# Mixer stage: the image projection in three steps, and two kinds of PSUM reads moved between scan and multiply

## The diff under test

Three things are moved; no arithmetic is added or dropped. The residual additions go from behind the multiplies of steps 4 and 6 to between scan and multiply of steps 5 and 7. The four instructions that split the projected rows of B and C into three bfloat16 parts go from the end of step 19 to between scan and multiply of step 20 (in the warm-up, which has no scans, to slot 20). The 12 matmuls of the image projection are issued 4, 4 and 4 in steps 14, 15 and 16, in place of 6 and 6 in steps 14 and 15.

```diff
@@ VectorE
             def pre_b(i, w, q, b):
-                if i == 19:
-                    dve.wait_ge(pp_made, use(w, "XP") + 1)
-                    dve.tensor_copy(bc[b][0:32, :], pp[64:96, 0:C]).then_inc(d_bc, 1)
...
-                    dve.tensor_tensor(bc[b][64:96, :], rest[32:64, :], bc[b][32:64, :], ALU.subtract).then_inc(d_bc, 1)
+                if i == 20 and isinstance(w, int) and w < 0:
+                    split_rows(w, q, b)
...
+            def split_rows(w, q, b):
+
+                dve.wait_ge(pp_made, use(w, "XP") + 1)
+                dve.tensor_copy(bc[b][0:32, :], pp[64:96, 0:C]).then_inc(d_bc, 1)
+                dve.wait_ge(d_bc, q * 4 + 1)
+                dve.tensor_tensor(rest[32:64, :], pp[64:96, 0:C], bc[b][0:32, :], ALU.subtract).then_inc(pp_read, 1)
+                dve.wait_ge(pp_read, use(w, "XP") + 1)
+                dve.tensor_copy(bc[b][32:64, :], rest[32:64, :]).then_inc(d_bc, 2)
+                dve.wait_ge(d_bc, q * 4 + 3)
+                dve.tensor_tensor(bc[b][64:96, :], rest[32:64, :], bc[b][32:64, :], ALU.subtract).then_inc(d_bc, 1)
@@ VectorE, step
                 if i == NS:
                     gated(q, b, 0)
+                if i in (5, 7) and not first(q):
+                    residual(q - 1, (i - 5) // 2, q, f"OUT{(i - 5) // 2}")
+                if i == 20 and more:
+                    split_rows(q, q + 1, 1 - b)
                 dve.wait_ge(d_scan, at + (i + 1))
                 dve.wait_ge(t_c, at + (i + 1))
                 dve.tensor_tensor(cell[:], cell[:], pc[:, 0:C].unsqueeze(1).to_broadcast([P, 2, C]), ALU.mult)\
                     .then_inc(d_hc, 1)
-                if i in (4, 6) and not first(q):
-                    residual(q - 1, (i - 4) // 2, q, f"OUT{(i - 4) // 2}")
@@ TensorE
             def pre_a(i, w, q):
-                if i in (14, 15):
-                    a = i - 14
-                    if a == 0:
+                if i in (14, 15, 16):
+                    if i == 14:
                         pe.wait_ge(patch_in, 16 * (q + 1))
                         free(w, "TOK")
-                    out = pp[:, a * D:(a + 1) * D]
-                    for k in range(KTOK):
-                        ins = pe.matmul(out, patches[:, k, a * P:(a + 1) * P], tokw[:, k, :],
+                    for n in range(4 * (i - 14), 4 * (i - 14) + 4):
+                        a, k = divmod(n, KTOK)
+                        ins = pe.matmul(pp[:, a * D:(a + 1) * D], patches[:, k, a * P:(a + 1) * P], tokw[:, k, :],
                                         start=(k == 0), stop=(k == KTOK - 1))
-                    if a == 1:
+                    if i == 16:
                         ins.then_inc(pp_made, 1)
```

## The computation

```python
h = patches @ tok_W + tok_b                      # 36 rows of 256 per sample
h = concatenate([h, txt], axis=1)                # 113 rows
x = layernorm(h)
gate = sigmoid(x @ W2 + b2)
u = sigmoid(causal_depthwise_conv(x @ W1 + b1))  # 512 channels
xp = u @ x_proj_w                                # 64 (delta) + 16 (B) + 16 (C)
delta = softplus(xp[..., :64] @ dt_proj_w + dt_proj_b)
for t in range(113):                             # 16 states per channel
    s = exp(delta_t * A) * s + delta_t * B_t * u_t
    y_t = sum_n(s[:, n] * C_t[n])
h = h + ((y + u * D_skip) * gate) @ Wo + bo
```

## The kernel as it stood

| what | value |
|---|---|
| time, median of 3 | 4638.85 us (4626.66 to 4643.09) |
| the profiled execution: its time, its span | 4641.42 us, 4639.7 us |
| mean granted TensorE clock | 0.89 |
| busy over the whole span | PE 80%, DVE 65%, POOL 52%, ACT 43% |
| scan L548 (DVE), 512 times | 2036 ns each |
| multiply L557 (DVE), 512 times | 1095 ns each |
| one group in the middle of the mixer (1100 to 1227 us) | DVE busy 112.18, PE 100.83, POOL 95.98, ACT 78.27 of 127 us |

### Its profile

The page is one execution under the profiler, slowest core; times in us unless marked ns, Lnnn a source line. Parts: engine busy times, 40 slices in busy tenths (PEclk is TensorE's granted clock), DMA queues, the critical chain, the costliest instruction groups (busy, mean ns, idle before and its releaser), DMA issues. The chain is left out here.

```text
span 4639.7 us, 58665 instructions
## 1 busy us (share of the span) xinstructions
PE 3694.8 (80%) x17806; PEld 2253.6 (49%) x17806; DVE 2995.8 (65%) x3876; ACT 1974.2 (43%) x3772; POOL 2420.4 (52%) x1778
## 2 busy tenths in 40 slices
PE   5778877877778787775887875999999996499990
PEld 2334433333334343334766653566666665366660
DVE  2988888888888889896566655666566655300112
ACT  4666556655666656641233331333333333221210
POOL 4777777777777777763122223444344431740325
PEclk8999999989899999987688886999999996599995
DMA  2000000000000000002111012000000002442656
GB/s 67 14 22 22 22 22 18 12 22 18 18 22 22 22 22 12 9 8 76 35 31 31 29 46 76 17 26 23 26 26 24 25 29 57 146 163 90 182 142 145
DMA packets 167141, 211.06 MB, mean 45 GB/s; under 512 B 15472, under 2 KB 151344, under 8 KB 166640
## 3 DMA queue, kind: packets, MB, share of 16 engines
q1 hardware_dynamic: 153424, 171.00, 12.3%
q0 software_dynamic: 12288, 33.57, 3.1%
q10 hardware_dynamic: 1184, 3.58, 0.2%
HBM read 137.52 MB, written 70.58 MB: 45 GB/s over the span
## 5 line engine op out<-in xcount | busy, mean ns | idle before, releaser
L340 POOL TENSOR_TENSOR m_dbu<-m_du,m_bs 128x904 f32<-128x904 f32 x512 | 1083.0, 2125 | 352.8 <-DVE m_hs L548 351.2
L548 DVE TENSOR_TENSOR_SCAN m_hs<-m_da,m_dbu 128x904 f32<-128x904 f32 x512 | 1042.5, 2036 | 69.1 <-ACT m_da L484 46.8
L669 PE MATMUL m_py<-m_hs,idf 128*128 128x452 f32 x2048 | 966.1, 598 | 1.2 <-DVE m_hs L557 1.2
L484 ACT ACTIVATE m_da<-m_delta,m_nega 128x448 f32<-128x448 f32 x1024 | 605.3, 628 | 251.8 <-DVE m_hs L548 240.7
L557 DVE TENSOR_TENSOR m_hs<-m_hs,m_pc 128x904 f32<-128x904 f32 x512 | 560.9, 1095 | 57.7 <-PE m_pc L660 41.8
L669 PEld LDWEIGHTS m_py<-m_hs,idf 128*128 128x128 f32 x2048 | 424.8, 208 | 259.1 <-issue 241.5
L1442 POOL TENSOR_TENSOR ga_pr<-ga_pr,ga_rec 113x1808 f32<-113x1808 f32 x64 | 205.4, 3210 | 558.3 <-DVE ga_rec L1517 558.3
L660 PE MATMUL m_pc<-m_bc,m_sel 96*128 96x452 bf16 x512 | 195.1, 381 | 295.3 <-DVE m_hs L557 295.1
L1513 DVE TENSOR_REDUCE ga_tot<-ga_pr 113x16 f32<-113x1808 f32 x64 | 130.3, 2036 | 295.1 <-ACT ga_pr L1458 295.1
L2095 DVE COPY ex_ans<-ex_pd 128x512 f32<-128x512 f32 x32 | 22.1, 692 | 460.7 <-PE ex_pd L2148 460.7
L660 PEld LDWEIGHTS m_pc<-m_bc,m_sel 96*128 96x128 bf16 x512 | 50.5, 99 | 484.5 <-DVE m_hs L557 453.1
(11 more groups left out here) (264 smaller groups left out, 6801.9 us busy)
## 6 DMA issues: line engine op xcount, KB each, us to landing
e_wi<-in_ewi SPq DMA_DIRECT2D x16, 1024.0 KB, 5.1
e_wo<-in_ewo SPq DMA_DIRECT2D x16, 1024.0 KB, 7.6
m_patches<-in_patches SPq DMA_DIRECT2D x16, 768.0 KB, 5.7
places<-ga_zero SPq DMA_DIRECT2D x64, 128.0 KB, 1.7
ex_tok<-places SPq DMA_DIRECT2D x16, 512.0 KB, 8.7
answers<-ex_ans SPq DMA_DIRECT2D x16, 512.0 KB, 9.4
h<-m_fresh SPq DMA_DIRECT2D x16, 448.0 KB
m_h<-h SPq DMA_DIRECT2D x16, 448.0 KB
```

The lines of the kernel that those rows point to most:

```text
L340: pool.tensor_tensor(dbu[i % 4][:], du[b][:, 2 * jp:2 * jp + 2].rearrange("p j s t -> p j (s t)"), bs[:, n, :].unsqueeze(1).to_broadcast([ ...
L484: ins = act.activation(da[i % 2][:, j * C:(j + 1) * C].rearrange("p (s t) -> p s t", s=QUAD)[:, :, 1:T], delta[b][:, 2 * jp + j, :, 1:T], ...
L548: dve.tensor_tensor_scan(cell[:].rearrange("p j c -> p (j c)"), da[i % 2][:, 0:2 * C], dbu[i % 4][:].rearrange("p j c -> p (j c)"), 0.0, A ...
L669: ins = pe.matmul(py[:, j, 0:C], idf[:, :], hs[i % 4][:, j, :], start=(n == 0), stop=(n == NS - 1))
```

## On the chip

Run time went down by 1.0%.

| | before | after |
|---|---|---|
| time, median (range) | 4638.16 us (4626.66 to 4643.09) | 4589.81 us (4583.86 to 4596.48) |
| ratio after / before | | 0.990, 95% interval 0.9881 to 0.9918 |
| profiled span | 4639.7 us | 4582.1 us |
| last multiply of the mixer starts at | 2131.0 us | 2082.9 us |

The kernel is 48 us faster. In the profiled executions the mixer ends 48.1 us earlier; the layers behind it, which the change does not touch, differ by 9.5 us (2508.7 and 2499.2 us from that multiply to the end of the span; over all the kernels of this study they lie between 2499 and 2509 us). The mixer has 15 passages from one group to the next, so the change is worth about 3.2 us per group.

The account below looks back on a forecast made before the run. VectorE's waits at pp reads were taken to bound the mixer, with TensorE nearly as full in steps 2 to 15. Terms 0.7, 0.3 and 2.1 us made 3.1 us per group, 43 us over 14 groups: 4598 us, range 4572 to 4624.

Parts of the forecast that it names:

- The sum: Mixer, all three moves together: 3.1 us per group over some 14 groups, 43 us or 0.9%, forecast 4598 us.
- The three terms: Forecast gains per group in the mixer: residual reads 0.7 us, image projection 0.3 us, projected rows 2.1 us.
- Residual: Residual reads of pp: a scan ahead covers the 1.86 us wait, but TensorE limits the gain to 0.7 us per group.
- Image projection: Steps 15 to 17: step-16 gating about 0.9 us earlier, step 17's read may wait 0.6 us; net 0.3 us.
- Projected rows: Split read: the scan of step 20 covers the 2.11 us wait whole, TensorE not the limit; net 2.1 us.
- it carries forward: After the split: the 2.1 us net gain carries forward through delta, row and decay work.
- the remark on less idling: Steps 19 to 21: less idling may leave TensorE at full clock more often; nothing added for it.
- The strongest way to the other side: Later TensorE accumulation delays ScalarE's chain 1.5 us per group, residual gain lost: about 4665 us; chance of slower 0.05.

## Afterwards

### Why the prediction was right in its sum and wrong in its parts

The main cause of the 48 us: two kinds of reads of the one PSUM bank pp stood where VectorE reached them before TensorE had filled it. A scan of 2.03 us now runs first, and most of the waiting is gone: the residual reads waited 45.6 us in 30 cases and wait 12.5 us in 3, the projected rows waited 30.3 us in 14 cases and wait 7.0 us in 10. Of the 3.13 us per group, measured from multiply to multiply, 1.38 come in steps 18 to 20 (the projected rows), 0.96 in steps 4 to 9 (the residual), 0.14 in steps 15 to 17 (the image projection), and 0.65 in steps 0 to 3 and 21 to 31, where nothing was moved. With the residual reads moved alone the kernel was 26 us faster, with the split of the projected rows moved alone 29 us.

- **The sum, 4598 us forecast, 4589.81 measured.** 3.1 us per group were forecast and 3.13 measured; that they agree so closely is partly luck. The three terms gave 2.48 us where they were expected, and the 0.65 us that fill the sum up lie in steps for which nothing was added. (The forecast lies 2 us above its own sum, 4638.85 less 43 us.) The mixer makes 48.1 us of it and not 43, as I counted 14 groups and there are 15.
- **Residual, 0.7 us per group forecast, 0.96 measured.** The mechanism was right: steps 4 to 6 gained 3.00 us and steps 7 to 9 gave back 2.04, because TensorE bounds that stretch. The size was read from the wrong number. I took the 0.74 us that TensorE's pc matmul had been idle, but that counts from the modelled end of a pipelined matmul. From the start of the output product to the start of pc it was 2.64 us, and one step earlier, undisturbed, 1.73 us (1145.06 to 1146.79 us): 0.91 us were lost. Another 0.34 us are in steps 0 to 3, where TensorE's sum into py in step 1 ran 0.41 us less over its full-clock time. They don't belong to the term: these steps were 0.45 us shorter with the residual moved alone, but 0.27 us shorter too with only the image projection spread, and not shorter at all (13.27 and 13.22 us) with the whole change but the residual reads behind the multiplies.
- **That TensorE holds the gain there** is shown by the same reads put behind the multiplies of steps 5 and 7, where the product is ready as well: the kernel took 4611.72 us, TensorE waited 0.60 and 0.34 us per group for the bank, and steps 4 to 9 were 1.34 us longer than with the reads between scan and multiply. An early return of the bank is worth as much as the missing wait.
- **Image projection, 0.3 us net forecast, 0.14 measured.** The wait at the token rows came out at 0.63 us, as forecast (0.6), and step 15 was shortened by 0.86 us (0.9); what was forecast too small is the new cost in step 17, 0.72 us and not 0.6. Spread alone, with the other two parts as before, it was worth 5 us (ratio 0.9987, 0.9977 to 0.9998), of which these steps make 2.
- **Projected rows, 2.1 us net forecast, 1.38 measured.** The step that failed is "the scan of step 20 covers the wait of 2.11 us whole. Net 2.1 us". Two costs were left out. The third of the four instructions, a cast from SBUF to SBUF, took 385 ns before and 726 ns on average after: freeing the scan's input starts a GpSimd product at the same moment (1180.36 us, 2.10 us long), and the cast that starts at 1181.82 ends 0.25 us behind it. With the split behind the multiply, where no such product runs, it took 386 ns again. The Trainium skill, SBUF — State Buffer, section "Who interferes with whom", says that a VectorE cast in a two-port mode and a GpSimd instruction exclude each other for the whole instruction, and that the one issued later blocks; the trace agrees, 385 against 726 ns. And a wait was left at the read, 0.5 us per group (7.0 us in 14 groups), nearly all of it in five groups: there the two pieces of TensorE's work ahead of it (the sum of step 18 and the projection) took 3.22 and up to 2.90 us, and a scan of 2.03 us does not cover that.
- **What I took for TensorE's work there was its clock.** The wait of 2.11 us was there because TensorE's sum into py and the projection in step 18 took 2.21 and 2.89 us, in a stretch with a granted clock of 0.66, partly at 1.2 GHz. With only the residual moved, eleven steps away, they took 1.68 us each at a granted clock of 1.00, after the same idle time of 3.17 us, and the wait was 0.41 us. The Trainium skill, TensorE: Matmul & The Clock Gate, section "Part 1: The HAM clock gate", says that how busy the engine has lately been sets its clock, and that where the change falls varies from run to run; the trace agrees that the same idle time is followed by either level. That is also part of why the parts do not add up: 26, 29 and 5 us alone make 60, together they are 48. In steps 18 to 20 they took 1.69, 1.57 and 0.42 us per group each by itself, and together 1.38; against that, steps 21 to 24 were 0.98 longer, 0.26 shorter and 0.78 longer, and together 0.20 shorter, so that over steps 18 to 24 the parts make 2.18 us and the whole 1.58. With the split moved alone, step 19 takes 6.16 us in 14 of 15 groups although the clock is low there; in the change as made it is 6.15 us in ten and 0.4 to 0.7 us more in the five groups just named. The move makes the kernel nearly indifferent to the clock in that step.
- **The forecast "it carries forward" and the remark on less idling.** After the change steps 21 to 24 are only 0.20 us shorter. But this stretch is where a wrong place costs: with the split behind the multiply of step 20 TensorE ran out of work, waited 2.74 us, came back at 1.2 GHz, and ScalarE was idle 4.18 us; the kernel took 4620.91 us, 31 us more than with the split between scan and multiply.
- **The strongest way to the other side** (4665 us, ScalarE's chain behind the projected rows pushed back) did not come about with the change as made. Its second half, ScalarE's chain pushed back, is what that last run showed, at 2 us per group, but by another way: TensorE ran out of work.

Of the 0.65 us per group in steps where nothing was moved, 0.54 lie in steps 0 to 3 and 21 to 24, and these go with TensorE's clock. Over the eight kernels, steps 0 to 3 take 12.7 to 12.8 us where the sum of step 1 is at its full-clock time of 1.68 us, 12.9 to 13.0 where it is 0.23 to 0.39 us over, 13.2 to 13.3 at 0.52 to 0.64, and 13.8 at 1.03. Steps 21 to 24 take 13.0 us where the sums of steps 20 to 22 are 0.55 to 0.65 us over in all, 13.2 at 1.20, 13.9 to 14.2 at 1.50 to 1.96, and 15.0 at 2.24. This is a comparison of kernels, and no run sets the clock by itself.

What stays open: how much of the 48 us is clock. Without the spread of the image projection the other two parts gave 4608.47 us with times from 4593 to 4619, and the 0.87 us per group by which steps 21 to 24 are longer in its profile go with TensorE at the low clock in step 20.

### What to carry to other kernels

When an engine in a steady pipeline reads what another has only just made, put one unit of its own work ahead of the read, and put the read where its producer still has something to do and gets the buffer back in time; "too early" cost here 26 and 29 us (what moving one kind of read alone gave back), and "one instruction too late" about 25 and 31 us (ratios to the kernel before of 0.9953 and 0.9967, where the change as made has 0.990). When the producer is nearly full, price the move by the producer's lost time from start to start and not by the consumer's wait. And before a wait is charged to the producer's work, look at its clock in that very step: a wait made of a low-clock stretch can move or vanish by any change of timing, and parts tested alone then need not add up.

### What the runs showed of the hardware that was not expected

- The same matmuls after the same idle time of 3.17 us took 5.10 us (2.21 and 2.89) in one kernel and 3.36 us in another, group after group (step 19: 7.7 us in 14 of 15 groups, and 6.04 us in 13 of 15). With only the image projection changed, both occur within one execution: 6.04 us in three groups and 7.7 us in eleven.
- A cast of 32 partitions by 452 elements from SBUF took 384 to 389 ns where GpSimd was idle at its start and 871 to 1012 ns where a GpSimd product was running, without exception over all eight kernels; the cast that reads PSUM stayed at 622 to 624 ns through all of it.
- The idle time printed for a matmul (0.74 us) and for the weight load in front of it (1.16 us) differ; from start to start 0.91 us were lost.
